# A first transform's rotation behind its even pieces, and earlier loads of first halves of the last image's tokens

## The diff under test

Two things are moved in the list of steps, and one load is split. The first block's parts (ScalarE) and rotation (VectorE) were put at the steps f + 1 and f + 2, right at and behind its fold; now the parts come behind piece i = 3 (step f + 4) and the rotation behind i = 5 (step f + 6), ahead of the pieces 6 to 9 that read it. The load of the last image's two blocks (n = 6, 7) is split: the first half `UA` is loaded by a new event `f_early` at the steps f + 25 and f + 27, and for n = 6 it waits for the stores of the groups up to 24 (13 on one semaphore, 12 on the other) in place of all 28 (14 and 14); the second half `UR` stays where the whole load was.

```diff
--- before.py
+++ after.py
@@ -163,14 +163,15 @@
             put(u, rests="" if w else "f_turn", firsts="f_turn" if w else "", n=2 * w + i)
             if i == 1:
                 if w == 0:
-                    put(u, rests="f_fold f_part")
-                    put(u + 1, rests="f_rotate")
+                    put(u, rests="f_fold")
                 if w + 2 < 6:
                     put(u, rests="f_load", n=w + 2)
         else:
             put(u, rests="f_dft", n=8 * w + i - 2)
             if w + 1 < 2 * NB:
                 put(u, rests={7: "f_fold", 8: "f_part", 9: "f_rotate"}.get(i, ""), n=w + 1)
+            if w == 0:
+                put(u, rests={3: "f_part", 5: "f_rotate"}.get(i, ""))
         if w % 2 and i in (5, 9):
             put(u, rests="f_store", n=w - 1 + (i == 9))
         for x in {(5, 5): (1,), (5, 9): (4, 5)}.get((w, i), ()):
@@ -182,6 +183,8 @@
     for i in range(14):
         put(f + 8 + i, rests="p_store", n=i)
     put(f + 24, rests="g_load")
+    put(f + 25, rests="f_early", n=6)
+    put(f + 27, rests="f_early", n=7)
     put(f + 28, rests="f_load", n=6)
     for x, at in ((2, 13), (3, 16), (6, 19), (7, 22), (0, 29)):
         put(f + at, rests="w_load", n=x)
@@ -1060,7 +1063,7 @@
                 for q in (n % 2, n % 2 + 2):
                     e.dma_start(D["VbD"][q % 2, q // 2, i:KF:len(TERMS)].rearrange("k c x -> k (c x)"),
                                 self.vp[t][16 * q:16 * q + 16, :]).then_inc(S["d_vb"], 16)
-            elif k in ("f_rev", "f_tables", "f_load", "f_store"):
+            elif k in ("f_rev", "f_tables", "f_early", "f_load", "f_store"):
                 self.spec.sync(e, k, n)
             elif k == "w_load":
                 load_weights(e, self.D, self.S, n)
@@ -1259,19 +1262,21 @@
             e.dma_start(self.rev[:, :], D["c_rev"]).then_inc(S["d_u0"], 16)
         elif k == "f_tables":
             e.dma_start(self.F, D["c_fwd"]).then_inc(S["d_once"], 16)
-        elif k == "f_load":
+        elif k in ("f_load", "f_early"):
             b, mp = n // 2, n % 2
             rows = lambda x: D["Un"][b, 392 * x:392 * x + 392, 256 * mp:256 * mp + 256].rearrange("(a p) x -> p a x", p=G)
             if n == 0:
                 e.wait_ge(S["d_un0"], 16 * 11)
                 e.wait_ge(S["d_un1"], 16 * 10)
             if n == 6:
-                e.wait_ge(S["d_un0"], 16 * 14)
-                e.wait_ge(S["d_un1"], 16 * 14)
+                e.wait_ge(S["d_un0"], 16 * (13 if k == "f_early" else 14))
+                e.wait_ge(S["d_un1"], 16 * (12 if k == "f_early" else 14))
             if n >= 2:
                 e.wait_ge(S["evod"], 2 * (n - 2) + 2)
-            e.dma_start(self.UA[n % 2], rows(0)).then_inc(S[f"d_u{n % 2}"], 16)
-            e.dma_start(self.UR[n % 2], rows(1)).then_inc(S[f"d_u{n % 2}"], 16)
+            if n < 6 or k == "f_early":
+                e.dma_start(self.UA[n % 2], rows(0)).then_inc(S[f"d_u{n % 2}"], 16)
+            if k == "f_load":
+                e.dma_start(self.UR[n % 2], rows(1)).then_inc(S[f"d_u{n % 2}"], 16)
         elif k == "f_store":
             b, blk = n // 2, n % 2
             e.wait_ge(S["fu"], 16 * b + 8 + 4 * blk + 4)
```

## The computation

```python
x = _nat_block(x, ...)                       # 7x7 windows, softmax, MLP with gelu
t = x.reshape(4, 3136, 128)
n = _ln_t(t); q, k, v = n @ Wq + bq, n @ Wk + bk, n @ Wv + bv
t = t + q * jnp.sum(k * v, axis=1, keepdims=True)
u = _ln_t(t)
Uf = jnp.fft.rfft(u, n=8192, axis=1)         # and of u with alternating signs
U_plus = jnp.fft.irfft(Vf * Uf)[:, :sl]      # Vf: 16 filters
out = einsum('btkd,k,kde->bte', U_plus, s, Mpp) + (minus part) + sum_i shift(u, i) @ Mu[i]
t = t + (the branch of four lengths that the weights select, by a softmax and one_hot)
```

## The kernel as it stood

| what | value |
|---|---|
| median of three executions | 1843.27 us (1840.15 to 1850.67) |
| the profiled execution, its span | 1845.46 us, 1844.1 us |
| PE, VectorE (DVE), ScalarE (ACT), GpSimd (POOL) busy | 94%, 71%, 65%, 35% |
| chain that ended last, by engine | PE 66%, DVE 13%, issue 5%, DMA 5%, POOL 4%, ACT 4% |
| mean granted clock of TensorE | 0.977 |

### Profiler output for the unedited kernel

How to read it: one execution, slowest core, us unless ns; L and a number is a source line. 1 busy time by engine, 2 the same in 40 slices (tenths; PEclk the granted TensorE clock), 3 DMA queues, 4 the chain that set the end, 5 groups by cost and what they waited for, 6 DMA issues and landing times.

```text
span 1844.1 us, 76476 instructions
## 1 busy us (share of the span) xinstructions
PE 1735.1 (94%) x32475; PEld 1391.2 (75%) x32475; DVE 1314.0 (71%) x3787; ACT 1200.3 (65%) x2619; POOL 638.5 (35%) x815
## 2 busy tenths in 40 slices
PE   5899999999999998988899999999999999999998
PEld 3566666666767666888788888888888888876666
DVE  2677778888877766694677777777777777647666
ACT  5788888887877654556677777777777777640000
POOL 6555555655555533040533122333323233100000
PEclk8999999999999998989999999999999999999999
DMA  4422333433233313387322212222221222368772
GB/s 118 114 80 75 104 84 91 113 90 97 73 99 85 95 53 98 132 242 231 94 56 59 56 46 68 68 59 57 58 58 45 68 68 55 89 177 215 209 203 78
DMA packets 266001, 182.52 MB, mean 99 GB/s; under 512 B 39888, under 2 KB 263022, under 8 KB 263966
## 3 DMA queue, kind: packets, MB, share of 16 engines
q1 hardware_dynamic: 262782, 176.07, 35.2%
q0 software_dynamic: 640, 1.16, 0.2%
q10 hardware_dynamic: 2240, 0.40, 0.1%
HBM read 107.03 MB, written 70.63 MB: 96 GB/s over the span
## 4 chain that ended last, share of the span: by engine, by line
PE 66%; DVE 13%; issue 5%; DMA 5%; POOL 4%; ACT 4%; SPq 3%; DVEq 0%; POOLq 0%; ACTq 0%
PE banks L1396 20%; PE banks L1374 10%; PE banks L1377 9%; PE banks L406 5%; DVE zone L607 4%; PE banks L400 3%; PE banks L1596 3%; PE banks L365 2%; SPq L1524 2%; PE banks L355 2%; DMA YL<-Yd 2%; PE banks L413 2%; PE banks L379 2%; DVE st L594 1%; PE banks L453 1%
## 5 line engine op out<-in xcount | busy, mean ns | idle before, releaser
L1429 DVE COPY Gm<-banks 128x448 f32<-128x448 f32 x896 | 553.2, 639 | 214.2 <-PE banks L1374 127.4
L1415 ACT ACTIVATE Gm<-banks 128x448 f32<-128x448 f32 x896 | 515.6, 629 | 202.7 <-PE banks L1374 151.3
L1396 PE MATMUL banks<-Gm,U 128*32 128x128 f32 x12544 | 519.0, 275 | 15.0 <-issue 8.7
L1396 PEld LDWEIGHTS banks<-Gm,U 128*32 128x32 f32 x12544 | 340.4, 110 | 60.2 <-issue 54.7
L1377 PE MATMUL banks<-V,zone 118*32 118x224 bf16 x7040 | 294.3, 260 | 0.5 <-issue 0.4
L1374 PE MATMUL banks<-V,zone 118*128 118x224 bf16 x1824 | 215.3, 261 | 0.8 <-ACT qT L1203 0.5
L869 POOL TENSOR_TENSOR W<-W,mx 128x280 f32<-128x280 f32 x196 | 130.6, 666 | 227.4 <-DVE mx L656 226.0
L1377 PEld LDWEIGHTS banks<-V,zone 118*32 118x32 bf16 x7040 | 194.9, 96 | 1.8 <-issue 1.4
L1374 PEld LDWEIGHTS banks<-V,zone 118*128 118x128 bf16 x1824 | 157.1, 98 | 47.3 <-issue 39.2
L1596 PE MATMUL banks<-YC,zone 98*98 98x256 f32 x768 | 171.3, 383 | 3.3 <-DVE YC L1668 3.3
L1596 PEld LDWEIGHTS banks<-YC,zone 98*98 98x98 f32 x768 | 128.1, 167 | 50.3 <-issue 7.6
(11 more groups left out here) (174 smaller groups left out, 2684.8 us busy)
## 6 DMA issues: line engine op xcount, KB each, us to landing
Yd<-YS SPq DMA_DIRECT2D x112, 224.0 KB, 4.3
W<-Vd SPq DMA_DIRECT2D x392, 49.0 KB
zone<-Yd SPq DMA_DIRECT2D x32, 392.0 KB
YL<-Yd SPq DMA_DIRECT2D x32, 392.0 KB
UL<-Ud SPq DMA_DIRECT2D x27, 448.0 KB, 4.0
zone<-Mbf SPq DMA_DIRECT2D x28, 256.0 KB
Vd<-W SPq DMA_DIRECT2D x56, 112.0 KB
T<-XR SPq DMA_DIRECT2D x28, 224.0 KB, 2.6
```

Source lines behind the costliest of these rows:

```text
L1396: ins = e.matmul(p[32 * x:32 * x + 32, :], self.U7[(2 * P + ch) % 3][:, sl, 8 * (3 - q):8 * (3 - q) + 32], self.Gm[:, par, r:r + 2, :], st ...
L1415: e.activation(dst, src, ACT.Copy).then_inc(S["gm_act"], 1)
L1429: v.tensor_copy(dst, src).then_inc(S["gm_dve"], 1)
```

## On the chip

The edit hardly moved the run time (-0.37%).

The median time is 1841.33 us (20 executions, 1835.41 to 1847.03) against 1847.62 us for the kernel before, measured beside it (20 executions, 1840.15 to 1856.06). The ratio is 0.9963, with a 95% interval of 0.995 to 0.9976. As a share of 1847.62 us that is 6.8 us faster, or 4.4 to 9.2 us; the two medians themselves are 6.3 us apart. The profiled executions are 8.8 us apart (spans of 1844.1 and 1835.3 us). PE is busy 94% of the span as before.

What follows compares the result with a forecast made beforehand. PE was taken to lead the chain of waits, standing still twice: 4.2 us and 3.1 us, together 7.3 of 1843.3 us. With a part lost in the last image, the forecast was 1837 us, between 1831 and 1843.

Steps and rivals of the forecast that it cites:

- First stop: PE's wait for VectorE's first rotation, ahead of the next transposes: moving the rotation was to save 4.2 us.
- The three terms: At the first rotation: 3.2 us less idle, 1.8 us from full clock, less 0.8 us for a new wait.
- A part should be lost in VectorE's and GpSimd's chains of the last image: In the last image, part of the summed 7.3 us was to be lost, leaving 1837 us.
- Second stop, the load: Behind the last row store: loading first halves earlier takes 1.3 us of traffic and 0.4 of issue off: 1.7 us.
- Second stop, the clock: Behind the last load's stop, PE's clock of 0.50 costs about 2.9 us; a shorter stop may save half, 1.4 us.
- The strongest way to the other side: Early loads hold back last row stores and weight loads, and ScalarE's parts delay evictions: 1853 us; chance of slower 0.03.

Runs made afterwards that it cites:

- the run that was to keep the clock out of it: The full change with constant matmuls added on PE ahead of block 4's and block 5's pieces; 1844.67 us in one execution, beside 1841.52 for the kernel before.

## Review

### Why the prediction was right, and where its steps missed

The first transform works in eight blocks, two for each image. A block is turned, its even pieces are folded by VectorE and multiplied by PE ("first pieces"), and its odd pieces are rotated by VectorE and multiplied ("rotated pieces"). Block 6 is the first that reads the last image's rows, once the last of them are stored; PE works on blocks 4 and 5 just ahead of its turn and around it. In the kernel before, PE stood still twice here. At the first stop it waited 3.54 us for rows that VectorE made only behind the first block's rotation. At the second it waited 3.23 us for block 6's load, which began behind the last row store. The change put the rotation later in the list of steps, and loaded the first halves of blocks 6 and 7 ahead of that store.

The forecast was 1837 us, 6.3 us under the 1843.3 of a median of three executions: 4.2 us for the first stop, 3.1 for the second, and 1.0 taken off for a part that was to be lost. Measured were 1841.3 us beside 1847.6 of the kernel before over 20 executions each, a ratio of 0.9963 (0.995 to 0.9976), or 6.8 us less. Both stops and the direction were forecast rightly; that the sums agree so well is in part luck, as the part that was to be lost was not lost, and the second stop's 3.1 us were more than the 2.5 us measured on average.

**The main cause** is that PE stood still twice for work that could lie elsewhere in the list of steps, and each stop went with matmuls at half clock. At the first stop 3.9 us were gained, at the second an estimated 2.5 us on average.

**First stop, forecast 4.2 us, measured 3.93.** The three terms held. The idle ahead of the transposes fell from 3.54 to 0.38 us (0.3 was forecast). The matmuls behind it went from a granted clock of 0.57 to 1.00: with the rotation left in place and the idle filled with 13 unneeded matmuls, the same stretch of work took 1.68 us less (1.8 was forecast), so it is the idle that brings the clock down. The new wait of the first rotated piece is 0.76 us (0.8 was forecast). With the rotation moved alone the kernel had a ratio of 0.9981 (0.9965 to 0.9997), and the work from the first block's first pieces to its first rotated piece took 11.81 us, as with the whole change (11.80), against 15.73.

**"A part should be lost in VectorE's and GpSimd's chains of the last image": wrong.** From the first block's rotated pieces to block 4's first pieces it takes 63.20 to 63.31 us in all eight profiles (the kernels before and after and six variants, one profile each), with or without the gain ahead. Why these chains take nothing of it was not tested.

**Second stop, the load: its size held, what comes last in its place was not foreseen.** 1.7 us were forecast for taking the first half's traffic and its issue off the second half. From the first load issued behind the last row store to the turn of block 6 it took 5.40 to 5.82 us in the four kernels whose loads were left as they were (late loads), where the turn waited for the load in each. In the kernel after, one of four with the first half loaded early (early loads), it took 4.03 us, with no wait for the load. So the load is there at least 1.4 to 1.8 us sooner. The forecast left PE waiting the rest of the 3.23 us, some 1.5 us. In fact no kernel with early loads waits for a load there: PE's own pieces ahead of the turn end last, and in the kernel after they were slow, 4.60 us in place of 2.92. Counted from block 4's first pieces the turn came 1.7 us sooner in this pair of profiles (22.50 against 24.23 us); as slow matmuls held it, that this too is 1.7 is luck, and over the four profiles with late loads and the four with early ones the means are 24.1 and 22.9 us. With the early load given to block 6 alone, the times up to the turn and up to block 5's rotated pieces are the same within 0.02 us (22.48 and 26.86 us, against 22.50 and 26.88). So no gain shows from block 7, and it is this one half, 0.4 MB ahead of the one that PE needs, that counts.

**Second stop, the clock: the step that failed.** I took half of a cost of 2.9 us as saved, 1.4 us, since a shorter stop should slow less. The cost itself was well sized: from the turn to block 5's rotated pieces it took 7.40 us before and 4.38 after (the 4.4 us at a granted clock of 0.50 give 2.2 of these 3.0; the rest lies behind them). But the stop vanished, and the clock still fell: the slow matmuls moved ahead of the turn, where they took 1.7 us more than at full clock. In this part of the kernel, where PE idles 6.1 and 2.4 us for VectorE's folds, the clock falls at another place from profile to profile. Where it falls on pieces ahead of a wait for the load, it costs little; behind that wait it costs all. In the kernel before it fell behind it (granted clock 0.50). In a kernel with the same late loads and the first idle filled, it fell ahead of it, 4.57 us for the pieces before the turn, and the stretch from the turn on took 4.46 us. So the 4.7 us that separate the two profiles at the second stop may hold up to 2.9 us (7.40 less 4.46, an estimate) that another execution of the kernel before need not lose. From block 4's first pieces to block 5's rotated ones, late loads took 28.4 to 31.6 us (mean 29.9) and early ones 26.9 to 28.3 us (mean 27.4). The two groups only just keep apart (28.35 against 28.29 us). Their difference of 2.5 us is my estimate for what the early loads gain, 1.2 us of it ahead of the turn and the rest behind it. With 3.9 us of the first stop this makes 6.4 us, inside the measured 4.4 to 9.2.

The times of whole executions bear this out only in part. The rotation moved alone gained 3.5 us (0.6 to 6.5). The early loads alone gained 2.0 us, between 5.7 us less and 1.7 us more, which does not show a gain by itself; and the full change cannot be told from the rotation moved alone by these times. That the early loads gain rests on the stretches.

The Trainium skill, page "TensorE: Matmul & The Clock Gate", section "HAM oscillation — how this bites in real kernels", says that a long wait for a DMA lets the array's clock fall, so that the next tile starts slow. The trace agrees: 0.50 behind the idle of 3.23 us. The same page, "Part 1: The HAM clock gate", says that the number of slow matmuls differs from run to run of one kernel. The runs agree: over 34 executions of the kernel before, the mean granted clock of the whole kernel lay between 0.970 and 0.979. Across kernels, the same pieces ahead of the turn took 2.92, 4.57 and 5.59 us in three that do the same there.

The strongest way to the other side, early loads that hold the last row stores back, did not come: from block 4's first pieces to the first load issued behind the last row store it took 18.41 us before and 18.47 after. 0.9 us of the 8.8 us between the two profiles lie behind block 5's rotated pieces, up to PE's last wait for GpSimd at the start of the second phase (53.3 against 52.4 us); three kernels with late loads were about as quick there as the kernel after (52.3 to 52.6 us), and one with early loads as slow as before (53.2), so this is no gain of the change.

What stays open is how the second stop's gain splits between load and clock in a given execution. There are four profiles each of kernels with late loads and with early ones, no kernel was profiled twice, and the run that was to keep the clock out of it had a fall of its own. So it is not shown either how much of the clock's moving goes with the kernel and how much with the execution.

### What to carry to other kernels

On an engine that walks a fixed list, put work with a late reader behind work that another engine waits for; the stop ends, and with it the slow matmuls behind it, which here made 1.7 of 3.9 us. Where a load waits for the last of several stores, split it by what each part needs, and send ahead only what stands in front of the part needed first. Count a fall of the clock as saved only where all the idle times around it go away, and look at more than one profile before its cost is put into a sum.

### What the runs showed that was not expected

The clock's falls are not tied to one place. Behind the idle of 6.1 us PE's pieces were slow in all six profiles where it was not filled (4.78 to 5.60 us for 16 matmuls, 2.92 where it was), but behind an idle of 2.5 us the same 24 matmuls took 7.54 us in one profile and 4.53 us in another, both with PE busy before that idle.

The second phase, which the change does not touch, took between 945.6 and 955.4 us over the eight profiles, from PE's first matmul behind its last wait for GpSimd to the end. This spread of 9.8 us is more than the whole effect: the effect can be placed only between points close around the change, and its size in the total only from many executions.
